# GpSimd's root of the norm behind the first instead of the third slot of gathers, in a mixture layer with deformable sampling

## The chip, the cores and the metric

The kernel runs on one core of a Trainium2 chip. The time is that of the device for one execution, in microseconds (us); the median of several runs counts, and lower is better.

## The reference, cut to what matters

The program is four blocks, each a convolution-like mixer and a feed-forward part on an image batch of 4 x 64 x 48 x 48. The change lies in the third block (its code calls it layer 2, tiles `l2f_...`): a deformable depthwise sampling, followed by a mixture of eight experts.

```python
# sampling: 9 points per position, 4 corners each, weighted and summed with a depthwise weight
for yi in (y0, y0 + 1.0):
    for xi in (x0, x0 + 1.0):
        wgt = (1.0 - jnp.abs(y - yi)) * (1.0 - jnp.abs(x - xi))
        ...
        g = jnp.take_along_axis(feat_flat, idx, axis=2).reshape(B, C, *y.shape[1:])
        out = out + g * (wgt * valid)[:, None]
...
out = jnp.einsum('bckhw,ck->bchw', sampled, dw_w.reshape(C, K * K))

# mixture: layer norm of the tokens, gate, the two best of eight experts
t = t + _L2_ffn_ref(_ln_t(t), ...)
logits = xf @ gate_w + gate_b
probs = jax.nn.softmax(logits, axis=-1)
top2_vals, top2_idx = jax.lax.top_k(probs, 2)
...
h = jax.nn.gelu(xf @ w1 + bb1, approximate=False)
acc + we[:, None] * (h @ w2 + bb2)
```

`_ln_t` divides by the root of the variance plus 1e-5; that root (as a power of -0.5) is the step that moves.

## The kernel before, in words

The 9216 tokens lie in 72 slots of 128 (one token per partition), and eight slots make a chunk: nine chunks (`CH = 8`, `NCH = 9`). Function `mixture_ffn` (stage `l2f`) runs the sampling and the mixture of this layer as one pipeline, each engine with its own hand-written order:

- **GpSimd (POOL)** issues the gathers. A slot is nine indirect DMAs (`Gather.pool`, L1918), one for each sampling point, each bringing 1 KB to each of the 128 partitions out of a table in DRAM into one of four row buffers (`NBUF = 4`). The buffer of slot s is free when TensorE has read slot s - 4 (`read`). Between gathers POOL computes the reciprocal root (`root`, L934): it waits for `var`, raises 16 columns to -0.5 (eight of this layer's norm, eight of the next layer's norm) and signals `rstd`. POOL does all of this in the order of the calls, one queue.
- **VectorE (DVE)** goes chunk by chunk (`chunk(i)`). It makes the norm of chunk i + 1 first: mean, centre, squares, variance (L976 to L987, then L682 to L684 for the norm of the following layer), then it waits for the root and scales (L994, L688) and splits the result into parts (L84, L1002). Then `combine(i)` runs through k = 0 to 7: multiply the gathered rows of slot 8(i + 2) + k by the corner weights (L1936, waits for the slot's rows), finish the slot before it (L1979 to L1983, waits for TensorE), weigh and add the experts' outputs of chunk i (L1044, L1061). After the eighth slot come the gate of chunk i + 1, the finish of the eighth slot, and the next turn of `chunk`. So the norm of chunk i + 1 needs all of its eight sampled slots, because sampling adds to the tokens X.
- **TensorE (PE)** sums the four corners of a slot by products with the identity (L1968), and does the experts' two layers (L1185, L1186; L1193, L1195), the turns of the normed tokens (L1149) and the gate's logits (L1155).
- **ScalarE (ACT)** does the gelu, copies and the staging of corner weights (L1926).
- **SyncE (SP)** writes the next layer's table from `late_xn` when a chunk of it is scaled (`TableNext.sync`).

Sampling runs two chunks ahead (`AHEAD = 2`): chunks 0 and 1 are sampled before the loop, and chunks 2 to 8 inside turns 0 to 6 (`sampled_chunks = 7`). With slots numbered from 0, POOL's order before is: slots 0 to 16, root 0, slots 17 and 18, root 1, slots 19 to 26, root 2, slots 27 to 34, root 3, and so on to root 7, slots 67 to 71; then roots 8, 9 and 10 with no gathers between them. Slot 16 is the first of chunk 2, so roots 1 to 7 each stand behind the third slot of a chunk. VectorE needs root i + 1 at the start of turn i.

Of the kernel before, what the change touches and what calls it, by code (L numbers as in the profile page):

```python
# [28 lines left out]
S = BY * BX  # L29
CH = 8  # L30
NCH = S // CH
# [808 lines left out]
AHEAD = 2  # L840


def mixture_ffn(nc, name, X, ident, rev_rank, A, layer, sampling_of=None, points_of=None, table_of=None):
# [7 lines left out]
    with Stage(nc, name) as st:  # L851
# [33 lines left out]
        NORM_AHEAD = 1 if sampling else 2  # L885
# [7 lines left out]
        sampled_chunks = NCH - AHEAD if sampling else 0  # L893
# [5 lines left out]
        @block.sync  # L899
        def _(sp):  # L900
            for h in (slice(0, C), slice(C, P)):
                sp.dma_start(gate_w[h], w("gate_w")).then_inc(s["gate"], 16)
            sp.dma_start(gate_b[:], w("gate_b").unsqueeze(0).to_broadcast([P, E_N])).then_inc(s["gate"], 16)
            for h in (slice(0, C), slice(C, P)):
                sp.dma_start(w1[h], w("W1").rearrange("e d h -> d e h")).then_inc(s["w1"], 16)
            sp.dma_start(b1[:], w("b1")).then_inc(s["b1"], 16)
            sp.dma_start(w2[:], w("W2").rearrange("e h d -> h e d")).then_inc(s["w2"], 16)
            sp.wait_ge(s["zero"], 2)
            for r in (0, LOW_ROW):
                sp.dma_start(b2[r:r + 1], w("b2").rearrange("e c -> (e c)").unsqueeze(0)).then_inc(s["b2"], 16)  # L910
            if points:
                points.sync_start(sp)
                points.sync(sp)
            if following:
                following.sync(sp)

        @block.gpsimd
        def _(pool):
            pool.memset(minus_half[:], -0.5).then_inc(s["const"], 1)
            if following:  # L920
                pool.memset(both_var[:, CH:], 1.0).then_inc(s["const"], 1)
            pool.memset(b2[:], 0.0).then_inc(s["zero"], 1)
            pool.memset(two_rows[:], 0.0).then_inc(s["zero"], 1)
            pool.wait_ge(s["zero"], 2)
            pool.memset(two_rows[0:1], 1.0).then_inc(s["const"], 1)
            pool.memset(two_rows[LOW_ROW:LOW_ROW + 1], 1.0).then_inc(s["const"], 1)
            pool.wait_ge(s["const"], CONSTS)
            if points:
                points.pool_start(pool)

            def root(c):
                pool.wait_ge(s["var"], c + 1)
                if following:
                    pool.tensor_tensor(both_rstd[:], both_var[:], minus_half[:], ALU.pow).then_inc(s["rstd"], 1)  # L934
                else:
                    pool.tensor_tensor(rstd, var, minus_half[:, 0:CH], ALU.pow).then_inc(s["rstd"], 1)

            if sampling:
                gather = sampling.gather
                gather.open(pool)  # L940
                gather.pool(pool, range(0, AHEAD * CH + 1))
                for c in range(NORM_AHEAD):
                    root(c)
                gather.pool(pool, range(AHEAD * CH + 1, AHEAD * CH + NBUF - 1))
                for i in range(sampled_chunks - 1):
                    root(i + 1)
                    gather.pool(pool, range((i + AHEAD) * CH + NBUF - 1, (i + AHEAD + 1) * CH + NBUF - 1))
                root(sampled_chunks)
                gather.pool(pool, range((NCH - 1) * CH + NBUF - 1, S))
            else:  # L950
                for c in range(NORM_AHEAD):
                    root(c)
            for i in range(sampled_chunks, NCH):
                if i + NORM_AHEAD < NCH:
                    root(i + NORM_AHEAD)
                if points and i:
                    points.pool(pool, i - 1)
            if points:
                points.pool(pool, NCH - 1)
            if following:  # L960
                for c in range(NCH, NCH + 2):
                    root(c)
# [863 lines left out]
NBUF = 4  # L1826
# [703 lines left out]
```

## Time and profile before

| what | us |
|---|---|
| median of three runs | 3822.52 |
| lowest and highest run | 3817.81, 3823.14 |
| profiled execution, its own time | 3821.71 |
| span of its instructions | 3819.8 |
| POOL busy in the span | 1692.2 (44%) |
| DVE busy in the span | 2332.8 (61%) |
| PE busy in the span | 2427.2 (64%) |

The span runs from the first to the last instruction of the profiled execution, and its own time is 1.9 us longer. Busy shares are means over all stages of the program; the stage of this change lies between about 1684 and 2653 us of the span. Times in rows are us from the span's start, and `L934` is line 934 of the kernel. Idle time in brackets stands ahead of the instruction of its row, with what ended it.

### The profile page before, as it was taken

The numbers are of one execution on the slowest core, as the hardware profiler recorded it, in microseconds if no ns is written. First come the engines' busy times: TensorE is split into PE (matmuls) and PEld (weight loads), VectorE is DVE, ScalarE is ACT, GpSimd is POOL, SyncE is SP. The second block draws the span as 40 slices with busy tenths as digits, with TensorE's granted clock in tenths as the row PEclk, the third lists the DMA queues.
The fourth block names the chain that finished last, engine by engine and source line by source line (L and its number), as shares of the span: only waits on it lengthen the run. The fifth ranks groups of instructions, "written<-read, shape, count | busy, mean of one in ns | idle before, by whom it ended". The sixth has DMA issues, their size and how long they took to land. (4 is left out here: it accounts for less than half of the span.)

```text
span 3819.8 us, 35587 instructions
## 1 busy us (share of the span) xinstructions
PE 2427.2 (64%) x13568; PEld 1869.6 (49%) x13568; DVE 2332.8 (61%) x2895; ACT 809.5 (21%) x1347; POOL 1692.2 (44%) x1499
## 2 busy tenths in 40 slices
PE   2868996980666889925566666686922455444541
PEld 2757995980233579912344444465312344334441
DVE  5982887120799678844466666673054666666656
ACT  1241553002233145400111111112100111111110
POOL 2000002000788511127777777741027777777730
PEclk7986998995889989957788888886965555555555
DMA  1000000005000011123333343331013333333321
GB/s 28 1 1 10 1 1 11 1 10 62 8 0 0 1 37 34 42 73 105 94 100 108 108 118 108 108 87 28 0 54 105 100 102 102 102 102 101 102 57 25
DMA packets 129052, 213.77 MB, mean 56 GB/s; under 512 B 47102, under 2 KB 83350, under 8 KB 128135
## 3 DMA queue, kind: packets, MB, share of 16 engines
q0 software_dynamic: 62208, 169.95, 15.4%
q1 hardware_dynamic: 66695, 41.81, 5.1%
q8 instruction: 96, 1.57, 0.2%
q14 instruction: 53, 0.43, 0.0%
HBM read 184.97 MB, written 26.69 MB: 55 GB/s over the span
## 5 line engine op out<-in xcount | busy, mean ns | idle before, releaser
L1918 POOL DMA_INDIRECT l3g_rows<-l_table,l_index x648 | 627.4, 968 | 196.8 <-issue 195.3
L1918 POOL DMA_INDIRECT l2f_rows<-l_table,l_index x648 | 624.9, 964 | 201.2 <-issue 192.5
L1968 PE MATMUL l2f_ps_sampled<-l2f_rows,ident 128*128 128x512 f32 (+1 forms) x1152 | 378.5, 486 | 218.2 <-DVE l2f_rows L1936 152.1
L1648 POOL TENSOR_TENSOR l1w_point<-l1w_hat_x,l1w_hat_a 128x1296 f32<-128x1296 f32 x100 | 291.6, 2952 | 350.7 <-ACT l1w_hat_x L1609 233.9
L1968 PEld LDWEIGHTS l2f_ps_sampled<-l2f_rows,ident 128*128 128x128 f32 x1152 | 199.9, 209 | 396.8 <-DVE l2f_rows L1936 224.6
L1693 PE MATMUL l1w_ps_acc<-l1w_part,ident 128*128 128x384 f32 x600 | 230.2, 527 | 206.6 <-DVE l1w_part L1668 206.6
L1942 DVE TENSOR_REDUCE l3g_sampled<-l3g_rows 128x576 f32<-128x2304 f32 x72 | 293.3, 4074 | 2.5
L1693 PEld LDWEIGHTS l1w_ps_acc<-l1w_part,ident 128*128 128x128 f32 x600 | 113.2, 201 | 323.5 <-DVE l1w_part L1668 234.8
L1936 DVE TENSOR_TENSOR l2f_rows<-l2f_rows,l2f_ps_near_weight 128x2304 f32<-128x2304 f32 x72 | 183.4, 2547 | 108.5 <-DMA l2f_rows<-l_table,l_index 108.5
L2215 PE MATMUL l3g_ps_turn<-ident,l3g_sampled 128*128 128x128 f32 (+1 forms) x360 | 93.0, 422 | 225.8 <-DVE l3g_sampled L1942 225.8
L2223 PE MATMUL l3g_ps_out<-l_taps_w,l3g_sampled_t 128*128 128x64 f32 (+1 forms) x720 | 182.2, 424 | 61.2 <-ACT l3g_sampled_t L2261 61.2
L1936 DVE TENSOR_TENSOR l3g_rows<-l3g_rows,l3g_ps_near_weight 128x2304 f32<-128x2304 f32 x72 | 183.4, 2547 | 51.3 <-DMA l3g_rows<-l_table,l_index 51.3
L2223 PEld LDWEIGHTS l3g_ps_out<-l_taps_w,l3g_sampled_t 128*128 128x128 f32 (+1 forms) x720 | 160.5, 317 | 101.4 <-ACT l3g_sampled_t L2261 81.2
L1253 ACT ACTIVATE l2f_hidden<-l2f_ps_hidden,l2f_b_t 128x512 f32<-128x512 f32 x144 | 93.5, 685 | 452.5 <-PE l2f_ps_hidden L1186 452.2
L1668 DVE TENSOR_TENSOR l1w_part<-l1w_v_halo,l1w_ps_share 128x1152 f32<-128x1152 f32 x100 | 135.3, 1353 | 75.1 <-DMA l1w_v_halo<-v_image 71.4
L2215 PEld LDWEIGHTS l3g_ps_turn<-ident,l3g_sampled 128*128 128x128 f32 (+1 forms) x360 | 62.6, 208 | 237.0 <-DVE l3g_sampled L1942 164.1
L1195 PEld LDWEIGHTS l2f_ps_expert<-l2f_w,l2f_hidden 128*128 128x128 f32 x1152 | 153.6, 207 | 3.8
L1679 DVE TENSOR_REDUCE l1w_ps_share<-l1w_point 128x144 f32<-128x1296 f32 x100 | 150.3, 1503 | 0.0
L1195 PE MATMUL l2f_ps_expert<-l2f_w,l2f_hidden 128*128 128x64 f32 x1152 | 149.2, 287 | 0.0
L2228 PE MATMUL l3g_ps_turn<-ident,l3g_parts 128*128 128x128 f32 x72 | 17.7, 428 | 203.5 <-DVE l3g_parts L2321 203.5
L1195 PEld LDWEIGHTS l1f_ps_expert<-l1f_w,l1f_hidden 128*128 128x128 f32 x1152 | 139.7, 191 | 5.6
L1195 PEld LDWEIGHTS l0f_ps_expert<-l0f_w,l0f_hidden 128*128 128x128 f32 x1152 | 139.9, 192 | 3.8
(533 smaller groups left out, 5142.7 us busy)
## 6 DMA issues: line engine op xcount, KB each, us to landing
l2f_rows<-l_table,l_index POOLq DMA_INDIRECT x648, 2.8
l3g_rows<-l_table,l_index POOLq DMA_INDIRECT x648
l_table<-l2x_xp SPq DMA_DIRECT2D x24, 320.0 KB
l_table<-late_xn SPq DMA_DIRECT2D x24, 320.0 KB
l1w_v_halo<-v_image SPq DMA_DIRECT2D x16, 320.0 KB
l_table<-l1f_next_zeros SPq DMA_DIRECT2D x4, 648.0 KB
load_x_channels<-in_x SPq DMA_DIRECT2D x4, 576.0 KB
v_image<-l1a_v SPq DMA_DIRECT2D x16, 144.0 KB
```

What stands on the lines that cost most here:

```text
L1195: mm = pe.matmul(ps_y[k % 2][:, e], hidden[:, e, k * P:(k + 1) * P], w2[:, e], start=False, stop=(e == E_N - 1))
L1253: act.activation(hidden[:, e, half * BANK:(half + 1) * BANK], ps_h[e % NH_BUF][:], ACT.Gelu, bias=b1_t[:, e:e + 1])\
L1648: pool.tensor_tensor(point[n % 2][:], hat_x[e][:], hat_a[(q * N + d) % 2][:], ALU.mult).then_inc(s["point"], 1)
L1668: dve.tensor_tensor(part[n % 2][:].rearrange("p (i m c) -> p i m c", i=QR, c=HD), v_h[:, q * QR + d:(q + 1) * QR + d, e * HEADS:(e + BX) * ...
L1679: dve.tensor_reduce(share[:, n % 2 * QS * HEADS:(n % 2 + 1) * QS * HEADS], point[n % 2][:].rearrange("p s (h k) -> p (s h) k", k=K2), AX, ...
L1693: mm = pe.matmul(acc[:, i, 0:BX * C], ident[:], part[n % 2][:, i * BX * C:(i + 1) * BX * C], start=(m == 0), stop=(m == NSTEP - 1))
L1918: pool.indirect_dma_start(out=self.rows[s % NBUF][:, k], out_offset=None, in_=self.table, in_offset=bass.IndirectOffsetOnAxis(ap=self.inde ...
L1936: dve.tensor_tensor(rows, rows, w.unsqueeze(2).to_broadcast([P, K2 * CORNERS, C]), ALU.mult).then_inc(self.weighed, 1)
L1942: return dve.tensor_reduce(self.sampled[n % 2][:], self.rows[n][:].rearrange("p k (r c) -> p k c r", c=C), AX, ALU.add)\
L1968: mm = pe.matmul(out, self.ident[:], self.gather.rows[n][:, points, q * C:(q + 1) * C], start=(q == 0), stop=(q == CORNERS - 1))
L2215: mm = pe.transpose(ps_t[k % 2][0:cols.stop - cols.start, m * P:(m + 1) * P], v[:, cols], ident[:])
L2223: mm = pe.matmul(ps_o[k % 2][:, 0:C], vt[k % 2][rows, m], taps_w[rows, m], start=(m == 0), stop=(m == NPAIR - 1))
```

## The change

The roots of chunks 1 to 7 are called ahead of two slots that stood ahead of them. POOL's order becomes: slots 0 to 16, root 0, root 1, slots 17 to 24, root 2, slots 25 to 32, and so on to root 7, slots 65 to 71; then roots 8, 9 and 10 as before. Each of roots 1 to 7 now stands behind the first slot of a chunk. Nothing else differs: the numbers of gathers, roots, waits and signals and the other engines' programs are the same.

```diff
                 gather.pool(pool, range(0, AHEAD * CH + 1))
-                for c in range(NORM_AHEAD):
-                    root(c)
-                gather.pool(pool, range(AHEAD * CH + 1, AHEAD * CH + NBUF - 1))
-                for i in range(sampled_chunks - 1):
-                    root(i + 1)
-                    gather.pool(pool, range((i + AHEAD) * CH + NBUF - 1, (i + AHEAD + 1) * CH + NBUF - 1))
-                root(sampled_chunks)
-                gather.pool(pool, range((NCH - 1) * CH + NBUF - 1, S))
+                root(0)
+                for i in range(1, sampled_chunks + 1):
+                    root(i)
+                    gather.pool(pool, range((i + AHEAD - 1) * CH + 1, min((i + AHEAD) * CH + 1, S)))
             else:
```

## Rows read from the trace of the kernel before

**Rows 1.** Grouped lines of POOL: busy us, mean ns | idle before, by releaser.

```profile
L1918 POOL DMA_INDIRECT l2f_rows<-l_table,l_index x648 | 624.9, 964 | 201.2 <-issue 192.5 <-PE l2f_ps_sampled L1968 7.7 <-POOLq L1911 0.9
L934 POOL TENSOR_TENSOR l2f_rstd<-l2f_var,l2f_minus_half 128x16 f32<-128x16 f32 x11 | 32.2, 2928 | 99.0 <-DVE l2f_var L684 70.7 <-DVEq L990 28.1
```

**Rows 2.** Timeline of POOL: start, duration, line, [idle before]; roots and some gathers.

```profile
1911.32 2.94 POOL L934 TENSOR_TENSOR l2f_rstd<-l2f_var,l2f_minus_half 128x16 f32<-128x16 f32 x1
...
1983.21 0.99 POOL L1918 DMA_INDIRECT l2f_rows<-l_table,l_index  x1 [0.30 <-issue]
...
2005.25 0.96 POOL L1918 DMA_INDIRECT l2f_rows<-l_table,l_index  x1 [0.30 <-issue]
2006.23 2.93 POOL L934 TENSOR_TENSOR l2f_rstd<-l2f_var,l2f_minus_half 128x16 f32<-128x16 f32 x1
2009.35 1.43 POOL L1918 DMA_INDIRECT l2f_rows<-l_table,l_index  x1 [0.19 <-issue]
...
2022.16 0.95 POOL L1918 DMA_INDIRECT l2f_rows<-l_table,l_index  x1 [1.29 <-PE l2f_ps_sampled L1968]
...
2481.19 2.93 POOL L934 TENSOR_TENSOR l2f_rstd<-l2f_var,l2f_minus_half 128x16 f32<-128x16 f32 x1
...
2496.87 0.94 POOL L1918 DMA_INDIRECT l2f_rows<-l_table,l_index  x1 [1.12 <-PE l2f_ps_sampled L1968]
...
2563.00 2.93 POOL L934 TENSOR_TENSOR l2f_rstd<-l2f_var,l2f_minus_half 128x16 f32<-128x16 f32 x1 [21.44 <-DVEq L990]
```

**Rows 3.** The root's result: who waited for it (us, times).

```profile
  DVE l2f_xn L994: 111.2, 9
```

**Rows 4.** Timeline of DVE: variances, scaling by the root, an eighth slot's weighting.

```profile
1888.07 0.69 DVE L994 TENSOR_TENSOR l2f_xn<-l2f_xn,l2f_rstd 128x512 f32<-128x512 f32 x1 [3.11 <-POOL l2f_rstd L934]
...
1905.72 0.17 DVE L987 TENSOR_SCALAR l2f_var<-l2f_var 128x8 f32<-128x8 f32 x1
...
1973.40 2.55 DVE L1936 TENSOR_TENSOR l2f_rows<-l2f_rows,l2f_ps_near_weight 128x2304 f32<-128x2304 f32 x1 [1.43 <-DMA l2f_rows<-l_table,l_index]
...
1992.68 0.19 DVE L684 TENSOR_SCALAR l2f_var<-l2f_var 128x8 f32<-128x8 f32 x1
2009.19 0.69 DVE L994 TENSOR_TENSOR l2f_xn<-l2f_xn,l2f_rstd 128x512 f32<-128x512 f32 x1 [16.32 <-POOL l2f_rstd L934]
...
2069.06 2.55 DVE L1936 TENSOR_TENSOR l2f_rows<-l2f_rows,l2f_ps_near_weight 128x2304 f32<-128x2304 f32 x1 [1.46 <-DMA l2f_rows<-l_table,l_index]
...
2543.52 2.56 DVE L1936 TENSOR_TENSOR l2f_rows<-l2f_rows,l2f_ps_near_weight 128x2304 f32<-128x2304 f32 x1 [1.21 <-DMA l2f_rows<-l_table,l_index]
...
2562.69 0.17 DVE L684 TENSOR_SCALAR l2f_var<-l2f_var 128x8 f32<-128x8 f32 x1
```

**Rows 5.** Timeline of PE: sampled groups of a slot, and what follows two of them.

```profile
1861.26 7.27 PE L1968 MATMUL l2f_ps_sampled<-l2f_rows,ident 128*128 128x512 f32 x16 [5.21 <-DVEq L1980]
...
2014.33 7.56 PE L1968 MATMUL l2f_ps_sampled<-l2f_rows,ident 128*128 128x512 f32 x16 [21.66 <-DVE l2f_rows L1936]
2021.69 0.48 PE L1193 MATMUL l2f_ps_expert<-l2f_b_parts,l2f_two_rows 128*128 128x512 f32 x1
...
2049.41 4.52 PE L1968 MATMUL l2f_ps_sampled<-l2f_rows,ident 128*128 128x512 f32 x16
...
2058.18 4.52 PE L1968 MATMUL l2f_ps_sampled<-l2f_rows,ident 128*128 128x512 f32 x16
2062.51 0.48 PE L1193 MATMUL l2f_ps_expert<-l2f_b_parts,l2f_two_rows 128*128 128x512 f32 x1
```

**Rows 6.** Windows: length, busy PE, PEld, DVE, ACT, POOL, then PEclk, DMA.

```profile
1780.00:1885.00 105.00, 61.01 (x144) 30.04 (x144) 45.56 (x45) 0.83 (x2) 74.68 (x79) 0.75 0.35 100
...
2009.00:2020.00 11.00, 5.67 (x7) 2.53 (x8) 9.09 (x8) 0.00 (x0) 8.37 (x10) 0.50 0.57 155
2020.00:2030.00 10.00, 9.69 (x49) 6.36 (x48) 6.33 (x6) 2.44 (x4) 6.88 (x8) 0.98 0.34 94
...
2050.00:2060.00 10.00, 9.69 (x48) 6.39 (x47) 7.57 (x7) 1.96 (x3) 7.56 (x9) 1.00 0.37 105
```

## The prediction

> **What bounds the kernel now.** I read the grouped lines of POOL (GpSimd) first. Its 648 gathers of the second layer are busy for 624.9 us, and the 201.2 us ahead of them are issue gaps but for 7.7 us of waiting for TensorE's read and 0.9 us for its own queue [rows 1]. So POOL issues gathers nose to tail: (624.9 + 201.2 - 7.7 - 0.9) / 648 = 1.262 us each, 11.36 us for the nine of a slot, 90.9 us for the eight slots of a chunk. POOL's timeline agrees: the roots of the steady chunks start at 1911.32, 2006.23, and the last of them at 2481.19 [rows 2], six periods of 569.87 / 6 = 94.98 us. Of that the gathers are 90.9 (their mean holds the longer first one behind a root, 1.43 against 0.96), and a root's start stands 3.12 ahead of the first gather behind it; the last us is waits for TensorE, 1.29 at 2022.16.
>
> VectorE waits for the root: 111.2 us in nine waits [rows 3], 16.3 in a steady chunk. Its timeline shows why [rows 4]: the variance is finished at 1992.68 + 0.19 = 1992.87, but POOL still has 13.4 us of gathers to issue before the root stands at the head of its queue at 2006.23. That stall is not what sets the pace. VectorE reaches the eighth slot of the next chunk at 2069.06 and still waits 1.46 us for its rows; it is through with everything the gathers had delivered. POOL's queue is the bound, and VectorE's stall is the slack of that bound.
>
> **The change part by part.** It removes and adds no instruction: 648 gathers and 11 roots stay. Roots 1 to 7 each move ahead of two slots, which is 18 indirect DMAs on POOL's own queue. SP's queue is not passed; its table writes follow the scaling, as before. Behind each moved root now stand eight slots of which VectorE needs the first seven before it can make the next variance; before it needed the first five, and three slots stood between the last of these and the next root. These three (34 us) covered VectorE's tail; the one slot left (11.4 us) cannot.
>
> *Where POOL will stand.* In the chunk shown, the third slot's gathers end with the root at 2006.23. Two slots earlier, the eighteenth gather counted back from 2005.25 starts at 1983.21 [rows 2]. The variance comes at 1992.87. So the root would wait 9.7 us in its first go, with 63 needed gathers queued behind it.
>
> *The loop that this closes.* Root start to the eighth slot's weighting is 2069.06 - 2006.23 = 62.83 and 2543.52 - 2481.19 = 62.33 [rows 2, 4]. Each holds a POOL wait for TensorE, 1.29 and 1.12 less the usual 0.30 [rows 2], which an earlier buffer release removes: 61.84 and 61.51, mean 61.7. In it are five slots behind the root; the change makes it seven, so 18 x 1.262 = 22.7 more: 84.4. From there VectorE works without a gap to the end of the variance: 1992.87 - 1973.40 = 19.47 and 2562.69 + 0.17 - 2543.52 = 19.34, taken as 19.4 [rows 4]. A root that waits for it starts 2563.00 - 2562.86 = 0.14 later. The loop is 84.4 + 19.4 + 0.14 = 103.9 us. POOL's own work per chunk is 90.9 + 3.12 = 94.0. The longer one rules, and POOL waits some 9.9 us in every chunk.
>
> *First and last chunk.* Root 1's variance ends at 1905.72 + 0.17 = 1905.89 [rows 4]; ahead of the two slots, root 1 starts at 1906.0, 5.3 us sooner than the 1911.32 of now. Between it and root 8 lie seven loops, the last one included, since the seven slots behind root 7 are the last gathers: 1906.0 + 7 x 103.9 = 2633.3. Root 8 starts at 2563.00 now. Behind it no gather is left and the order is the old one, so the difference goes through to the end: **+70.3 us**.
>
> *VectorE's stall.* Each of its waits for the root falls to about the 3.11 us that it is where POOL is ready (the first wait [rows 4]), so some 83 us of its 111.2 go. What is late next is the rows: slots land every 11.36 us, and VectorE waits for them at slots 1 to 7. This costs no more than the loop has.
>
> *TensorE.* Its step now is 2058.18 - 2049.41 = 8.77 us at granted clock 1.00, the high level of 2.4 GHz [rows 5, 6], so it will idle 2.6 us in each 11.36. After the long idle ahead of a chunk the granted clock is 0.50 (1.2 GHz, [rows 6]), and the sampled group then takes 7.36 us to the next instruction in place of 4.33 (2014.33 to 2021.69, 2058.18 to 2062.51). In the stretch where only the sampled groups run, TensorE is busy 61.01 of 105 us at a mean 0.75 [rows 6], and a group takes up to 7.27 [rows 5]. At such a mix a step would grow by 7.36 - 4.33 = 3.0 at most, to 11.8, and by less on average, so the landings still about cover it; I cost it at nothing, with 2 us a chunk (14 us) as the upper bound of the likeliest case. A gain is excluded while the landings pace. The Trainium skill, page "TensorE: Matmul & The Clock Gate", section "Loop structure matters more than you think", says that a loop which waits for a DMA ahead of each burst of matmuls lets the clock drop. By that rule the whole burst would run at the low level; its price stands under the rivals.
>
> The sum is made against the profiled execution's own 3821.7 us, 0.8 below the 3822.5 median of the runs: 3821.7 + 70.3 = **3892 us**.
>
> **The rivals.**
> *The clock falls for good.* At the low level the step is 8.77 x 7.36 / 4.33 = 14.9 us, over the 11.36 of the landings, and TensorE paces slots 1 to 6: 5 x 3.5 = 17.7 us a chunk, and 124 in seven: 4016 us. It decides once the step exceeds 11.36. Against it, a TensorE that falls behind has no idle left, and the gapless stretch behind a slow first group ran at the high level again (0.50, then 0.98 and 1.00 [rows 6]). This is the case that the Trainium skill's rule on DMA waits would give.
> *No POOL wait, no change.* If VectorE's tail were shorter than the one covering slot, POOL would still be gapless: 3822 us. It needs a tail under 19.4 - 9.9 = 9.5 us; the two rows say 19.4. The same time results if the moved root did not in fact precede the two slots; the order of calls in the diff speaks against that.
> *Faster.* The mechanism is VectorE's stall: if VectorE, not the gathers, set the pace, a root 13.2 us sooner in six chunks and 5.3 in the first would bring 6 x 13.2 + 5.3 = 84.5: 3737 us. It decides where POOL passes the first slot after the variance is made, and that needs gathers with slack of 9.9 us a chunk. Against it stand the gapless queue [rows 1] and the 1.46 us for which VectorE waits for rows in spite of its stall [rows 4].
>
> **How the numbers follow.** The loop as worked out has 0.86, and 3892. The clock rival has 0.07, no change 0.04, faster 0.03. Bounds of the likeliest: a spacing of 1.25 (0.95 busy behind a gap of 0.30, as at 2022.16 but for its wait) takes 7 x 63 x 0.012 = 5 off; the lowest run of before lies 4 below the profiled one; together some 13 off with a tail 0.5 shorter per chunk: 3879. Above, the 14 us for the clock and 4 for the spread: 3910. So 3879 to 3910; no other case is reached. A change of 0.2%, 7.6 us, is about what the runs can tell from none. Faster 0.03, same 0.04, slower 0.93.
>
> **What would show it.** Right: roots 2 to 8 start about 104 us apart, each of roots 2 to 7 with about 10 us of POOL idle ahead of it that ends with VectorE's variance, and root 1 with 18; VectorE's wait for the root near 3.1 us and waits for rows at seven slots of eight; TensorE's clock in a chunk near 0.8. The loop is wrong if the roots stay 95 us apart (no POOL wait), or if the tail from the eighth slot's weighting to the variance is not 19.4. The sum is wrong if the stretch after root 8 changes, and the clock's part if the sampled groups take 7 us in the middle of a chunk.

## The result and the profile after

The changed kernel runs in 3887.14 us (median of four runs, 3881.99 to 3891.27) against 3822.07 for the kernel before (one run more than in the table of times before): 65.1 us longer, ratio 1.0172, 95% interval 1.0154 to 1.0189. The forecast was 3892, with 3879 to 3910. The profiled execution took 3890.49, its span 3888.5.

POOL's timeline of the changed kernel, in the columns of [rows 2]: all roots of the stage but the last, and the first gathers behind two of them.

```profile
1881.63 2.94 POOL L934 TENSOR_TENSOR l2f_rstd<-l2f_var,l2f_minus_half 128x16 f32<-128x16 f32 x1 [6.80 <-DVEq L986]
1902.57 2.90 POOL L934 TENSOR_TENSOR l2f_rstd<-l2f_var,l2f_minus_half 128x16 f32<-128x16 f32 x1 [18.01 <-DVEq L986]
1905.65 1.45 POOL L1914 DMA_INDIRECT l2f_rows<-l_table,l_index  x1 [0.18 <-issue]
...
2005.87 2.94 POOL L934 TENSOR_TENSOR l2f_rstd<-l2f_var,l2f_minus_half 128x16 f32<-128x16 f32 x1 [10.00 <-DVEq L986]
2009.00 1.43 POOL L1914 DMA_INDIRECT l2f_rows<-l_table,l_index  x1 [0.19 <-issue]
...
2109.78 2.94 POOL L934 TENSOR_TENSOR l2f_rstd<-l2f_var,l2f_minus_half 128x16 f32<-128x16 f32 x1 [10.03 <-DVEq L986]
...
2213.54 2.93 POOL L934 TENSOR_TENSOR l2f_rstd<-l2f_var,l2f_minus_half 128x16 f32<-128x16 f32 x1 [9.92 <-DVEq L986]
...
2317.63 2.93 POOL L934 TENSOR_TENSOR l2f_rstd<-l2f_var,l2f_minus_half 128x16 f32<-128x16 f32 x1 [9.96 <-DVEq L986]
...
2421.15 2.93 POOL L934 TENSOR_TENSOR l2f_rstd<-l2f_var,l2f_minus_half 128x16 f32<-128x16 f32 x1 [10.17 <-DVEq L986]
...
2524.66 2.93 POOL L934 TENSOR_TENSOR l2f_rstd<-l2f_var,l2f_minus_half 128x16 f32<-128x16 f32 x1 [10.15 <-DVEq L986]
...
2628.63 2.93 POOL L934 TENSOR_TENSOR l2f_rstd<-l2f_var,l2f_minus_half 128x16 f32<-128x16 f32 x1 [21.40 <-DVEq L986]
2665.39 2.89 POOL L934 TENSOR_TENSOR l2f_rstd<-l2f_var,l2f_minus_half 128x16 f32<-128x16 f32 x1 [33.84 <-DVE l2f_var L684]
```

In the kernel before, roots 1 to 7 had no idle time of POOL ahead of them ([rows 2] shows three of the seven). Now root 1 has 18.01 us and each of roots 2 to 7 about 10, and VectorE's variance ends each wait. The seven loops from root 1 (1902.57) to root 8 (2628.63) take 726.06 us, 103.72 each.

The other side is in POOL's grouped lines, and in the view of the root's result (who waited for it), answering [rows 1] and [rows 3].

```profile
L1914 POOL DMA_INDIRECT l2f_rows<-l_table,l_index x648 | 619.3, 956 | 197.3 <-issue 191.5 <-PE l2f_ps_sampled L1964 4.9 <-POOLq L1907 0.9
L934 POOL TENSOR_TENSOR l2f_rstd<-l2f_var,l2f_minus_half 128x16 f32<-128x16 f32 x11 | 32.1, 2922 | 176.8 <-DVEq L986 106.4 <-DVE l2f_var L684 70.4
```

```profile
  DVE l2f_xn L990: 27.9, 9
```

The gathers themselves cost about as before (816.6 us with their gaps against 826.1). POOL's idle time ahead of roots grew from 99.0 to 176.8, while VectorE's fell from 111.2 to 27.9. VectorE's timeline shows the tail of one chunk, from the eighth slot's weighting to the scaling, in the columns of [rows 4].

```profile
2090.26 2.55 DVE L1932 TENSOR_TENSOR l2f_rows<-l2f_rows,l2f_ps_near_weight 128x2304 f32<-128x2304 f32 x1 [3.99 <-DMA l2f_rows<-l_table,l_index]
...
2101.54 0.76 DVE L1975 TENSOR_TENSOR l2f_sampled<-l2f_ps_sampled,l_dw 128x576 f32<-128x576 f32 x1
...
2109.46 0.17 DVE L684 TENSOR_SCALAR l2f_var<-l2f_var 128x8 f32<-128x8 f32 x1
2112.75 0.69 DVE L990 TENSOR_TENSOR l2f_xn<-l2f_xn,l2f_rstd 128x512 f32<-128x512 f32 x1 [3.11 <-POOL l2f_rstd L934]
```

2109.46 + 0.17 - 2090.26 = 19.37 us of tail; the root then starts at 2109.78 and VectorE waits 3.11 us for it instead of 16.32. Its waits for rows grew instead (108.5 us in all before, 338.4 now): in a chunk like this one it waits for the rows of every slot but the first, 3.99 us ahead of the eighth.

To the whole, in the profiled executions: root 0 to root 8 takes 747.00 us against 677.90 (1885.10 to 2563.00), 69.1 more; from root 8 to the end of the span it is 1259.9 against 1256.8; and what lies ahead of root 0 was 3.5 us shorter. 69.1 + 3.1 - 3.5 = 68.7, the difference of the spans.

### The profile page after: what moved, and what is told of

It is laid out like the page before. It is cut to its first block and busy times, and to the rows that moved or that the text cites. A ratio compares the mean times of both kernels' runs of the same rounds, so it can differ in the third digit from the quotient of the medians.

```text
span 3888.5 us, 35587 instructions
## 1 busy us (share of the span) xinstructions
PE 2510.2 (65%) x13568; PEld 1909.7 (49%) x13568; DVE 2332.3 (60%) x2895; ACT 809.7 (21%) x1347; POOL 1687.1 (43%) x1499
## 5 line engine op out<-in xcount | busy, mean ns | idle before, releaser
L1964 PE MATMUL l2f_ps_sampled<-l2f_rows,ident 128*128 128x512 f32 (+1 forms) x1152 | 434.3, 539 | 238.3 <-DVEq L1976 171.2
L1964 PEld LDWEIGHTS l2f_ps_sampled<-l2f_rows,ident 128*128 128x128 f32 x1152 | 220.4, 228 | 455.7 <-DVE l2f_rows L1932 245.8
L1932 DVE TENSOR_TENSOR l2f_rows<-l2f_rows,l2f_ps_near_weight 128x2304 f32<-128x2304 f32 x72 | 183.8, 2553 | 338.4 <-DMA l2f_rows<-l_table,l_index 338.4
```

The costliest lines, as they stand in the source:

```text
L1932: dve.tensor_tensor(rows, rows, w.unsqueeze(2).to_broadcast([P, K2 * CORNERS, C]), ALU.mult).then_inc(self.weighed, 1)
L1964: mm = pe.matmul(out, self.ident[:], self.gather.rows[n][:, points, q * C:(q + 1) * C], start=(q == 0), stop=(q == CORNERS - 1))
```

## The experiments

All are compared with runs of the kernel before on the same chip. The theory to be tested is that a loop from root to root through VectorE's tail sets the pace once it is longer than POOL's own 94 us for a chunk. For each kernel the profile gives the time from root 0 to root 8 (677.90 us in the kernel before), free of what the rest of the program does.

**The root's place, one slot at a time.** Three kernels put the same roots behind the second slot, ahead of the first, and behind the fourth. In short form, against the changed kernel:

```diff
-                    gather.pool(pool, range((i + AHEAD - 1) * CH + 1, min((i + AHEAD) * CH + 1, S)))
+                    gather.pool(pool, range((i + AHEAD - 1) * CH + J, min((i + AHEAD) * CH + J, S)))  # J = 2, 0, 4
```

Written out, the last range of each runs to S, and the slots ahead of root 1 are split accordingly.

> Roots 1 to 7 behind the second slot of their chunk. Loop theory: VectorE needs six slots behind the root, so the loop is 61.7 + 11.4 + 19.4 + 0.14 = 92.6 us, under POOL's own 94.0; POOL waits only ahead of root 1 (some 6 us) and loses the waits for TensorE of the old order (0.7 in a chunk); roots 94 to 95 us apart; 3815 to 3824, no change against the kernel before. Linear rival (each slot by which a root moves up costs the same, half of the 65 us of the change): 3854.

Measured: 3826.85 us against 3824.41, ratio 0.9998 (0.9988 to 1.0009): no change, and 3 us above the range expected. Of roots 1 to 7 only root 1 waits (6.35 us); the period is over 94 us in every chunk, and root 0 to root 8 takes 681.0.

> Roots 1 to 7 ahead of the first slot of their chunk. Loop theory: VectorE needs eight slots behind the root, the loop of the change grows by one slot, 103.7 + 11.4 = 115.1 us; root 8 some 145 us later than in the kernel before; POOL waits over 20 us ahead of roots 2 to 7; 3967. Linear rival (32.5 us a slot): 3919. Rival by VectorE's stall (earlier roots shorten it): no slower than the change, 3887.

Measured: 3959.09, ratio 1.0353 (1.0336 to 1.0370).

> Roots 1 to 7 behind the fourth slot of their chunk. Loop theory with four buffers: the first gather behind the root is the fifth slot's, whose buffer is free only when TensorE has read the first slot, which VectorE weighs after the root; POOL waits about 12 us there in every chunk, period 94 + 12.3 = 106; root 8 some 80 us later; 3902. Rival (a root later than the third slot costs POOL nothing, VectorE's stall alone grows): 3822. Linear rival (each slot down gains 32.5): 3790.

Measured: 3885.86, ratio 1.0162 (1.0145 to 1.0179). POOL's timelines of the three, one chunk of each: behind the second slot, ahead of the first, behind the fourth.

```profile
1999.63 2.93 POOL L934 TENSOR_TENSOR l2f_rstd<-l2f_var,l2f_minus_half 128x16 f32<-128x16 f32 x1
...
2094.50 2.94 POOL L934 TENSOR_TENSOR l2f_rstd<-l2f_var,l2f_minus_half 128x16 f32<-128x16 f32 x1
```

```profile
2021.57 2.94 POOL L934 TENSOR_TENSOR l2f_rstd<-l2f_var,l2f_minus_half 128x16 f32<-128x16 f32 x1 [21.40 <-DVEq L989]
...
2136.72 2.94 POOL L934 TENSOR_TENSOR l2f_rstd<-l2f_var,l2f_minus_half 128x16 f32<-128x16 f32 x1 [21.28 <-DVEq L989]
```

```profile
2027.01 2.93 POOL L934 TENSOR_TENSOR l2f_rstd<-l2f_var,l2f_minus_half 128x16 f32<-128x16 f32 x1
2042.08 1.02 POOL L1917 DMA_INDIRECT l2f_rows<-l_table,l_index  x1 [12.14 <-PE l2f_ps_sampled L1967]
...
2133.27 2.94 POOL L934 TENSOR_TENSOR l2f_rstd<-l2f_var,l2f_minus_half 128x16 f32<-128x16 f32 x1
```

The periods of the chunks shown are 94.87, 115.15 and 106.26 us, where the theory has 94, 115.1 and 106: the second and third slots lie in a trough between two walls. Where the root stands earlier, POOL waits for VectorE's variance; where it stands later, POOL waits for the buffer that TensorE frees after the root. The second slot refutes the linear rival (half the loss for half the way), and the fourth refutes the rival that a later root is free. The totals of the last two came out 8 and 16 us under what was expected; see the last section.

**Every other root.** Roots 2, 4 and 6 stand behind the first slot, the others behind the third. The edit is cut to what matters, against the kernel before.

```diff
-                gather.pool(pool, range(AHEAD * CH + 1, AHEAD * CH + NBUF - 1))
...
+                behind = [3, 1, 3, 1, 3, 1, 3]
+                for i in range(1, sampled_chunks + 1):
+                    root(i)
+                    last = (i + AHEAD) * CH + behind[i] if i < sampled_chunks else S
+                    gather.pool(pool, range((i + AHEAD - 1) * CH + behind[i - 1], last))
```

> Roots 2, 4 and 6 behind the first slot, roots 1, 3, 5 and 7 behind the third. Each moved root waits for its own variance, since its distance to the root before it is six slots, 71 us of POOL's work against 61.7 + 19.4 + 0.1 = 81.2; the next root has ten slots, 117 us, and does not wait. So three waits of 9 to 10 us: 3850. Rival (the cost comes only where one moved root follows another and the order shifts as a whole): 3822. Rival (all the cost is in the first moved root): 3832.

Measured: 3840.26, ratio 1.0043 (1.0026 to 1.0060), 15.9 us. Its POOL timeline has three waits:

```profile
1990.71 2.93 POOL L934 TENSOR_TENSOR l2f_rstd<-l2f_var,l2f_minus_half 128x16 f32<-128x16 f32 x1 [9.95 <-DVEq L989]
...
2108.36 2.93 POOL L934 TENSOR_TENSOR l2f_rstd<-l2f_var,l2f_minus_half 128x16 f32<-128x16 f32 x1
...
2189.60 2.94 POOL L934 TENSOR_TENSOR l2f_rstd<-l2f_var,l2f_minus_half 128x16 f32<-128x16 f32 x1 [9.97 <-DVEq L989]
...
2387.90 2.93 POOL L934 TENSOR_TENSOR l2f_rstd<-l2f_var,l2f_minus_half 128x16 f32<-128x16 f32 x1 [9.96 <-DVEq L989]
```

Each moved root pays its own 10 us and its unmoved neighbour pays none, so the cost neither needs a chain of moved roots nor lies in the first. Root 0 to root 8 took 703.35, 25.5 more than before, for an expected 28 to 30; the total is 10 us less than expected, and the profile's last chunk 11.8 us shorter (last section).

**VectorE's tail, longer.** The gate (16 short operations, 4.1 us) is computed twice, with the same values, in the changed kernel and in the kernel before.

```diff
             def gate(c):
+                if sampling:
+                    gate_once(c, chain(dve, s["again"], c * GATE_STEPS))
+                gate_once(c, chain(dve, s["dve"], c * (SHIFT_STEPS + GATE_STEPS) + SHIFT_STEPS))
```

> The changed kernel with every gate computed twice over (16 more short operations of VectorE, 4.1 us, same values). Loop theory: VectorE's tail is on POOL's path in each of the seven loops and ahead of root 1, where POOL waits too; 8 x 4.1 = 33 us, and up to 4 more in chunk 7: 3920 to 3924. Rival (TensorE's sampled group ends the tail, as the late gate's small gain could mean, and hides most of the longer gate): 3887 to 3895.

> The kernel before with the same doubled gate. POOL-bound theory: VectorE has 13 us of slack ahead of each root, so only the last tail (ahead of root 8) and perhaps chunk 7's gate are on the path: 4 to 8 us, 3826 to 3830. Rival (VectorE's tail is on the path here too): 33 us, 3855.

Measured: 3923.02 for the changed kernel with it (ratio to the kernel before 1.0272, 1.0254 to 1.0289, where the change alone has 1.0172), and 3816.61 for the kernel before with it (0.9991, 0.9981 to 1.0001). POOL's timeline of the first:

```profile
2016.13 2.93 POOL L934 TENSOR_TENSOR l2f_rstd<-l2f_var,l2f_minus_half 128x16 f32<-128x16 f32 x1 [14.07 <-DVEq L986]
...
2123.99 2.94 POOL L934 TENSOR_TENSOR l2f_rstd<-l2f_var,l2f_minus_half 128x16 f32<-128x16 f32 x1 [14.07 <-DVEq L986]
```

POOL's wait grew from 10.0 to 14.07 and the mean of the seven loops from 103.72 to 107.72: the same 4.1 us of VectorE are on the path in the one kernel and, but for the last tail, in slack in the other. In the kernel before with it, root 0 to root 8 is 678.9, 1.0 more; its total came out under the expected 3826 to 3830, with a last chunk 11 us shorter (last section). This settles which chain the change closed. That the total of the changed kernel met its expectation is in part chance: from root 0 to root 8 it gained 32.1 us of the expected 33, but from root 8 to root 10 it took 72.5 us against 76.2, where up to 4 more was expected.

**VectorE's tail, shorter.** The gate is moved out of the tail, to between the variance and the scaling, where VectorE waits for the root anyway.

```diff
-                for step in norm_steps(c, first_pass):
+                for n, step in enumerate(norm_steps(c, first_pass)):
+                    if n == 4 and while_waiting:
+                        while_waiting()
...
-                    norm(i + NORM_AHEAD, False)
+                    norm(i + NORM_AHEAD, False, (lambda: gate(i)) if late else None)
...
-                if not last_chunk:
+                if not last_chunk and not sampling:
                     gate(i + 1)
```

> The changed kernel with the gate of a chunk (16 short operations of VectorE, 4.1 us) moved out of the tail, to where VectorE waits for the root. If the tail of 19.4 us is VectorE's own work alone, the loop is 4.1 us shorter, seven times: 3858. If TensorE's sampled group of the eighth slot stands right behind the gate (in the changed kernel it ended at 2100.65, 0.9 us ahead of the finish that needs it), only some 0.7 us a chunk is gained: 3882.

> The kernel before with the same move of the gate. POOL is the bound there and has no wait that ends with a variance: 3822, no change, while VectorE's stall for the root grows. Rival (VectorE's work sets the pace in both kernels): some 25 us faster, 3797.

Measured: 3875.38 (ratio 1.0142, 1.0126 to 1.0157) and 3803.28 (0.9953, 0.9939 to 0.9966). In the changed kernel the seven loops fell from 103.72 to 102.54 us each ((2625.54 - 1907.76) / 7), 1.2 of the 4.1. TensorE's timeline of the changed kernel says why, together with the finish at 2101.54 above; the row by itself is VectorE's same finish in the kernel with the late gate:

```profile
2093.69 7.15 PE L1964 MATMUL l2f_ps_sampled<-l2f_rows,ident 128*128 128x512 f32 x16 [3.29 <-DVEq L1976]
2100.65 0.48 PE L1189 MATMUL l2f_ps_expert<-l2f_b_parts,l2f_two_rows 128*128 128x512 f32 x1
```

```profile
2104.99 0.76 DVE L1980 TENSOR_TENSOR l2f_sampled<-l2f_ps_sampled,l_dw 128x576 f32<-128x576 f32 x1 [3.40 <-PE l2f_ps_sampled L1969]
```

The sampled group of the eighth slot is through 0.9 us ahead of the finish. Take VectorE's 4.1 us away and TensorE's group ends the tail: with the late gate the finish waits 3.40 us for it. So the tail has two members close together: adding to VectorE's adds all of it, taking from it gains little.

In the kernel before, the expected "no change" was wrong by 18 us, and the total by itself lies nearer to the rival's 3797. The profiled run took 3812.24 us, and its roots speak against the rival: their six periods from root 1 to root 7 take 566.15 us against 569.87, 0.6 us less each and not 4.1, as POOL's gathers with their gaps took 822.8 us in the stage in place of 826.1. Another 2.9 us came from the last tail, ahead of root 8, which is on the path in either kernel and which I had left out of the expectation. Root 0 to root 8 is thus 671.3, 6.6 less, and the last chunk was 8.9 us shorter (last section). The median lies 9 us below this profiled run, and no trace shows where these 9 us came from.

**The root off POOL.** VectorE makes the root with eleven short operations, and POOL issues gathers alone.

```diff
-                gather.pool(pool, range(0, AHEAD * CH + 1))
...
+                gather.pool(pool, range(S))
...
+                step(dve.tensor_scalar(root_y[:].bitcast(I32), both_var[:].bitcast(I32), 1, None, ALU.logical_shift_right))
+                step(dve.tensor_scalar(both_rstd[:].bitcast(I32), root_y[:].bitcast(I32), -1.0, float(0x5f3759df), ALU.mult, ALU.add))
+                for n in range(3):
+                    step(dve.tensor_tensor(root_y[:], both_rstd[:], both_rstd[:], ALU.mult))
+                    step(dve.scalar_tensor_tensor(out=root_y[:], in0=root_y[:], scalar=-0.5, in1=both_var[:], op0=ALU.mult, op1=ALU.mult))
+                    step(dve.scalar_tensor_tensor(out=both_rstd[:], in0=root_y[:], scalar=1.5, in1=both_rstd[:], op0=ALU.add, op1=ALU.mult))
```

> The roots of this layer made by VectorE itself (a first guess from the bits and three Newton steps, eleven short operations, 2.7 us); POOL issues the 648 gathers without a root among them. Loop theory: POOL's chunk is 90.9 us with no root, its 818 us of gathers from 1686.07 end at 2504, the eighth slot of the last sampled chunk is weighed some 37 us sooner, and VectorE's 2.7 us more lie in slack: 3784. Rival (VectorE or TensorE sets the pace once POOL is free): 3810 to 3822.

Measured: 3780.21, ratio 0.9893 (0.9878 to 0.9908), faster than both kernels. VectorE's timeline and POOL's grouped lines:

```profile
2529.82 0.17 DVE L684 TENSOR_SCALAR l2f_var<-l2f_var 128x8 f32<-128x8 f32 x1
2530.14 0.17 DVE L963 TENSOR_SCALAR l2f_root_y<-l2f_var 128x16 int32<-128x16 int32 x1
...
2532.23 0.17 DVE L968 SCALAR_TENSOR_TENSOR l2f_rstd<-l2f_root_y,l2f_rstd 128x16 f32<-128x16 f32 x1
2532.55 0.69 DVE L997 TENSOR_TENSOR l2f_xn<-l2f_xn,l2f_rstd 128x512 f32<-128x512 f32 x1
```

```profile
L1923 POOL DMA_INDIRECT l2f_rows<-l_table,l_index x648 | 621.1, 959 | 201.7 <-issue 191.9 <-PE l2f_ps_sampled L1973 8.8 <-POOLq L1916 0.9
```

From variance to scaling it is 2.56 us on VectorE, no longer than the 3.11 us that it waits for an idle POOL. The last of these variances stands at 2529.99 where the kernel before has 2562.86, 33 us sooner, for an expected 37; most of the rest of the 41 us came from the last chunk, 8.7 us shorter in the profile (last section).

## Why the prediction was right

- *POOL's queue as the bound of the kernel before.* Shown: 4.1 us more of VectorE's work in each chunk moved root 8 by 1.0 us, and taking the roots off the queue brought the last sampled chunk's variance 33 us sooner, in a kernel 1.1% faster.
- *The loop.* 103.9 us forecast, 103.72 measured; POOL's wait 9.9 against 9.92 to 10.17; ahead of root 1 18 against 18.01; the tail 19.4 against 19.37. VectorE's wait for the root fell by 83.3 us, forecast 83.
- *The sum.* 70.3 us forecast; 68.7 in the profiled executions, 65.1 between the medians, with the four runs of the changed kernel 9 us apart. Root 8 moved 69.1 against root 0.
- *TensorE, costed at nothing.* The cost was right for this kernel (the loop is 103.72 us), but the step missed twice. The sign named for its being wrong was badly chosen: groups in the middle of a chunk did take 7 us, and it cost nothing. And the tail of 19.4 was read where the eighth slot's group ran at the high level (4.5 us); in the changed kernel that group took 7.15 and left 0.9 us to the finish that needs it. No landing covers this group, only VectorE's own work between weighting and finish, and the prediction took the tail over as VectorE's alone: that the tail held is in part luck.

```profile
2026.68 6.21 PE L1964 MATMUL l2f_ps_sampled<-l2f_rows,ident 128*128 128x512 f32 x16 [2.17 <-DVEq L1976]
2037.46 4.51 PE L1964 MATMUL l2f_ps_sampled<-l2f_rows,ident 128*128 128x512 f32 x16 [1.13 <-DVEq L1976]
2048.69 7.47 PE L1964 MATMUL l2f_ps_sampled<-l2f_rows,ident 128*128 128x512 f32 x16 [4.30 <-DVEq L1976]
```

In TensorE's timeline of the changed kernel the group behind a 1.13 us gap took 4.51 us and the one behind 4.30 took 7.47; all sampled groups together grew from 378.5 to 434.3 us. The granted clock of a chunk was 0.80 to 0.91. The group behind the 4.30 ran at a mean 0.59 (2048.70 to 2055.97), and the work right behind it at 1.00 again (2056.00 to 2060.40). The Trainium skill's rule on waits for DMA ahead of a burst ("TensorE: Matmul & The Clock Gate", "Loop structure matters more than you think") thus shows in the first group behind a wait, and not in the burst as a whole. The landings every 11.36 us hid it in slots 1 to 7. The argument against that rival was also weaker than written, as the last section shows.
- *The stretch behind root 8, taken as unchanged.* It held in this pair (roots 8 to 10 took 76.17 us against 76.53), but not in all of the nine kernels tried after it; the last section has the numbers.

## What to carry to other kernels

Where one in-order queue is the bound, an engine that waits 111 us on it is only showing its own slack. Moving the awaited step forward in the queue gained nothing here even where its input was ready in time (the second slot), and cost 65 us where it was not. Count what stands behind the step on the queue and is needed for its next input: seven slots, the consumer's tail and the step itself made a loop of 104 us against 94 us of work. What gained was to take the step off the bound queue.

## What the runs showed that was not expected

In these traces TensorE stays at its low level through a stretch in which it has work without a pause. Windows of the last chunk (between the last two roots of the stage), in the columns of [rows 6]: the changed kernel, the gapless part of this window in it, and the kernel with the roots ahead of the first slot.

```profile
2665.40:2704.80 39.40, 32.55 (x131) 30.08 (x131) 17.47 (x23) 6.30 (x10) 2.88 (x1) 0.50 0.08 20
```

```profile
2671.20:2698.80 27.60, 27.60 (x113) 25.59 (x112) 10.35 (x12) 3.44 (x5) 0.00 (x0) 0.50 0.06 17
```

```profile
2748.30:2776.80 28.50, 21.60 (x131) 19.65 (x131) 17.50 (x23) 6.18 (x10) 2.93 (x2) 0.74 0.11 28
```

The same 131 matmuls take 39.4 us at a granted clock of 0.50 (1.2 GHz, 27.60 us of them without a pause of TensorE in the profile) or 28.5 at a mean of 0.74. The profiles of the kernel before, of the change, of the root behind the second slot and of the late gate in the changed kernel show the first, with 39.4 us each; the other seven show 27.6 to 30.7. In the profiles this is most of what three of the totals above missed by (8, 16 and 10 us under the expectation for the roots ahead of the first slot, behind the fourth, and every other root), and it makes the difference of two medians of kernels of this kind uncertain by some 10 us. There is one trace for each kernel, so the level of the last chunk in the other runs of a median is not shown; what decides it was not tried and stays open. It also means that a stretch without idle time does not by itself bring the high level back, though the prediction had argued so from the middle of a chunk.
